# A gated cross-attention and feed-forward block on one core: the second batch's scores in twelve row blocks, the first row maxima sixteen pieces earlier, and two more groups of four texts

## The chip, the core and the metric

The kernel runs on one core of a Trainium2 chip. Its engines are TensorE (PE in the rows; PEld is its weight load), VectorE (DVE), ScalarE (ACT), GpSimd (POOL) and SyncE (SP), which issues most transfers. The metric is the device time of one execution in microseconds; before, it is the median of three runs. On one core there is only that core to wait for.

## The reference, cut to what matters

`x` has 2 batches of 2048 rows and 512 columns, `ctx` 77 text rows for each batch. All is float32.

```python
def xattn(features, text, q_masks, Ws, W, w, b, Wcw, bcw, Wcb, bcb):   # features = layernorm(x)
    txt_proj  = einsum('btd,de->bte', text, Ws)
    feat_proj = einsum('bfd,de->bfe', features, W)
    h   = tanh(txt_proj[:, None, :, :] + feat_proj[:, :, None, :] + b)   # 2 x 2048 x 77 x 512
    rho = einsum('bftd,d->bft', h, w[:, 0]) + (1 - qm)[:, None, :] * NEG
    att = softmax(rho, axis=-1)
    txt_h = einsum('bft,btd->bfd', att, text)
    w_s, b_s = tanh(txt_h @ Wcw.T + bcw), tanh(txt_h @ Wcb.T + bcb)
    return w_s * features + b_s
x = x + tanh(g_xattn) * xattn(layernorm(x), ...)
x = x + tanh(g_ffn) * ffn(layernorm(x), ...)     # gate, up, silu, down; int8-like rounding of x, weights and hidden
```

The cost is in `h`: 161 million tanh values, each then multiplied by `w` and summed over the 512 columns.

## The kernel before, in words

**Pieces.** The 512 columns are four chunks of 128, which lie on the partitions. A piece is one text row `t` with one chunk `e`: `tanh(feat + atxt[:, e, t])` over the rows of one batch, a 128 x 2048 tile for batch 0. TensorE multiplies the tile by a chunk of `w`, which stands as one column in a 128 x 32 weight of zeros, so that the sum over the chunk falls on PSUM row `t % 32` of a block of 32 rows. A tile has four parts of 512 rows of `x`, and each part writes another 32 of the 128 PSUM partitions (a column group of TensorE). Bank `t // 32` holds 32 texts, so three banks hold 77. Batch 1 takes only its first 1536 rows this way (three parts, three column groups, the fourth left out); its last 512 rows come at the end, in units of up to 12 pieces of 128 x 512 summed by VectorE and put through one tanh each.

**Numbers of pieces.** A phase `ph` is one chunk of one batch: 77 pieces; phases 0 to 3 are batch 0, 4 to 7 batch 1. So pieces 0 to 307 are batch 0, 308 to 615 batch 1 (`LAST` = 616), and 616 to 923 the last 512 rows.

**Two ways to a tanh.** Most pieces are a ScalarE `ACTIVATE` (line L814) into one of three ring slots. The others go by fours, called groups here: the sum of the four texts' tanh is written as rational functions of `E = exp(2 feat)`, made once for a phase by ScalarE (`exp_e`, L797). For a group, VectorE makes a polynomial (`x_poly`: L1059, L1062 twice, L1064), its reciprocal (`x_recip`, L1069) and a product with `E` (`x_term`, L1081); GpSimd makes two more products (L693, L695), save for the last group of a batch, where VectorE does (L1087). These four tiles are four pieces for TensorE. `GROUPS` says how many groups each phase has: (3, 4, 3, 4, 4, 4, 4, 3), 29 in all.

**Order.** The code is written out engine by engine. A planner, `make_plan`, runs through assumed costs when the program is built and gives the order of the pieces (`PLAN`) and the piece at which VectorE starts each step of a group (`X_OPS`). All other work is tied to piece numbers: VectorE goes through `for p in range(EARLY, PIECES)` and at each `p` first does the chores of tables such as `MAX0_AT`, `FEAT_COPY_AT`, `QUANT_AT`, `RHO_AT` and then the group steps. TensorE takes the pieces strictly in order, and each waits for its tile; before a piece come its chores (projections L1408, transposes of weights L1533). ScalarE runs at most three tiles ahead, since a slot is free only when its piece is scored:

```python
for p in range(EARLY, LAST):                      # ScalarE
    if p in EXP_E_AT:
        exp_e(EXP_E_AT[p])                        # ph 1: act.wait_ge(first_done, 1)
    if p in ACT_NO:
        act.wait_ge(scored, slot_free(a))
        nc.scalar.activation(slot(a)[...], feat[...], ACT.Tanh, bias=atxt[...])
```

**First maxima.** `row_max` (L957) takes the largest absolute value of each row of the normalised `x` of batch 0, sixteen tiles, at pieces 30, 32, ... 60 (`MAX0_AT`). The last five tiles lie in memory that `E` of phase 1 overwrites, so `exp_e(1)` at piece 57 waits for the last maximum (`first_done`).

**Between batches.** When piece 307 is scored, VectorE copies the three score banks out (`soft_rho`, L1103, at pieces 308 to 310), and batch 1 writes the same banks: the first piece that opens a bank waits for its copy. `add_text` (L1043) makes the sums of the last 512 rows; the first 24 may start when the last group's fourth piece is scored, since they use its memory, and the others when piece 615 is.

## Time and profile before

| What | us |
|---|---|
| median of 3 runs (1340.91 to 1341.83) | 1341.47 |
| the profiled execution | 1341.68 |
| its span, first to last instruction | 1339.8 |
| share of the span busy: PE, DVE, ACT, POOL | 84%, 87%, 87%, 21% |
| batch 0 by pieces (first ScalarE tile to the first score copy) | 49.7 to 551.1 |
| batch 1 by pieces (to the first tanh of the last rows) | 551.1 to 949.7 |

The profiled execution took 1.9 us more than its span and 0.2 us more than the median. Shares of busy time are means over stages; the work after about 1090 us is the feed-forward part, which the change does not touch.

### The profile page before, as it was taken

The numbers are of one execution on the slowest core, as the hardware profiler recorded it, in microseconds if no ns is written. First come the engines' busy times: TensorE is split into PE (matmuls) and PEld (weight loads), VectorE is DVE, ScalarE is ACT, GpSimd is POOL, SyncE is SP. The second block draws the span as 40 slices with busy tenths as digits, with TensorE's granted clock in tenths as the row PEclk, the third lists the DMA queues.
The fourth block names the chain that finished last, engine by engine and source line by source line (L and its number), as shares of the span: only waits on it lengthen the run. The fifth ranks groups of instructions, "written<-read, shape, count | busy, mean of one in ns | idle before, by whom it ended". The sixth has DMA issues, their size and how long they took to land. (4 is left out here: it accounts for less than half of the span.)

```text
span 1339.8 us, 17419 instructions
## 1 busy us (share of the span) xinstructions
PE 1123.9 (84%) x7031; PEld 343.0 (26%) x7053; DVE 1164.4 (87%) x1287; ACT 1163.9 (87%) x776; POOL 279.7 (21%) x239
## 2 busy tenths in 40 slices
PE   7897379897876997799898898898666689999998
PEld 5321012121111221122121221121111154444443
DVE  7699599999999993798979989996699958888776
ACT  4999599998998999989999989889999965554695
POOL 6124522232422220042232222431000000000000
PEclk9999699988998999899999999999898899999999
DMA  6000011110010000000000010000000015633196
GB/s 230 1 16 1 16 32 55 56 32 1 16 32 24 24 1 33 1 0 1 16 16 33 22 44 22 0 1 24 1 0 1 1 32 156 197 81 88 61 362 214
DMA packets 45108, 65.15 MB, mean 49 GB/s; under 512 B 19003, under 2 KB 21067, under 8 KB 45029
## 3 DMA queue, kind: packets, MB, share of 16 engines
q1 hardware_dynamic: 44128, 63.72, 15.0%
q8 instruction: 55, 0.90, 0.3%
q10 hardware_dynamic: 197, 0.32, 0.1%
q14 instruction: 24, 0.20, 0.0%
q0 software_dynamic: 704, 0.01, 0.0%
HBM read 46.20 MB, written 14.16 MB: 45 GB/s over the span
## 5 line engine op out<-in xcount | busy, mean ns | idle before, releaser
L814 ACT ACTIVATE big<-big,atxt 128x2048 f32<-128x2048 f32 (+1 forms) x491 | 829.3, 1773 | 40.1 <-PE ps L1501 39.5
L1501 PE MATMUL ps<-big,wslide 128*32 128x512 f32 x3504 | 518.5, 614 | 133.3 <-ACT big L814 130.4
L1069 DVE RECIPROCAL big<-big 128x1536 f32<-128x1536 f32 (+1 forms) x29 | 327.3, 11287 | 0.2
L1501 PEld LDWEIGHTS ps<-big,wslide 128*32 128x32 f32 x3504 | 95.1, 110 | 504.1 <-ACT big L814 394.7
L1043 DVE TENSOR_SCALAR big<-big,atxt 128x512 f32<-128x512 f32 x308 | 123.6, 478 | 26.8 <-PE ps L1501 24.2
L1634 PE MATMUL ps<-aux,wgu 128*128 128x512 bf16 x666 | 146.0, 379 | 0.7
L1408 PE MATMUL ps<-big,aux 128*128 128x512 f32 x256 | 140.4, 638 | 1.5 <-ACT big L725 1.2
L1501 PE MATMUL ps<-big,xflat 128*32 128x512 f32 x808 | 124.4, 618 | 14.2 <-DVE big L1069 10.2
L820 ACT ACTIVATE big<-big 128x6144 f32<-128x6144 f32 (+1 forms) x27 | 134.7, 5079 | 0.3 <-DVE big L1043 0.3
L1469 PE MATMUL ps<-big,wslide 128*32 128x512 f32 x616 | 89.5, 696 | 43.3 <-ACT big L820 43.3
L865 ACT ACTIVATE aux<-ps,xflat 128x512 f32<-128x512 f32 x88 | 60.3, 687 | 68.8 <-PE ps L1634 65.1
L693 POOL TENSOR_TENSOR big<-big 128x1536 f32<-128x1536 f32 (+1 forms) x14 | 56.5, 4038 | 207.1 <-DVE big L1064 195.2
L1634 PEld LDWEIGHTS ps<-aux,wgu 128*128 128x128 bf16 x680 | 66.5, 98 | 80.0
L1062 DVE SCALAR_TENSOR_TENSOR big<-big,aux 128x1536 f32<-128x1536 f32 (+1 forms) x42 | 82.8, 1971 | 1.5
L1352 DVE SCALAR_TENSOR_TENSOR big<-ps,xflat,aux 128x512 f32<-128x512 f32 x88 | 66.0, 750 | 17.6 <-PE ps L1634 13.4
L1651 PE MATMUL ps<-wd,wgu 128*128 128x512 bf16 x344 | 75.6, 379 | 0.4
L1408 PEld LDWEIGHTS ps<-big,aux 128*128 128x128 f32 x256 | 39.1, 188 | 99.1 <-issue 97.3
L1355 DVE TENSOR_REDUCE xflat<-big 128x1 f32<-128x512 f32 x88 | 60.4, 686 | 3.0
L681 POOL COPY xflat<-aux 128x16 f32<-128x16 f32 x29 | 12.7, 440 | 220.8 <-PE ps L1501 220.8
L695 POOL TENSOR_TENSOR big<-big 128x1536 f32<-128x1536 f32 (+1 forms) x14 | 55.8, 3987 | 1.1
L693 POOL TENSOR_TENSOR big<-big,wd 128x2048 f32<-128x2048 f32 x7 | 32.4, 4631 | 101.1 <-DVE big L1064 101.1
L876 ACT ACTIVATE big<-big,gmax 128x1408 int16<-128x1408 f32 x32 | 46.4, 1460 | 3.5 <-DVE gmax L1315 3.5
(212 smaller groups left out, 986.8 us busy)
## 6 DMA issues: line engine op xcount, KB each, us to landing
aux<-in_x_dram SPq DMA_DIRECT2D x96, 256.0 KB, 2.9
out_dram<-aux SPq DMA_DIRECT2D x32, 256.0 KB, 3.7
hidden_spill<-big SPq DMA_DIRECT2D x6, 768.0 KB, 4.2
big<-hidden_spill SPq DMA_DIRECT2D x6, 768.0 KB, 6.8
wgu<-in_x_dram SPq DMA_DIRECT2D x11, 256.0 KB, 6.1
aux<-in_L_ffn_w_gate_dram SPq DMA_DIRECT2D x11, 256.0 KB, 2.6
aux<-in_L_ffn_w_up_dram SPq DMA_DIRECT2D x11, 256.0 KB, 3.0
aux<-in_L_ffn_w_down_dram SPq DMA_DIRECT2D x4, 704.0 KB, 4.1
```

Source lines behind the costliest of these rows:

```text
L693: nc.gpsimd.tensor_tensor(terms[1][:, 0:width], terms[0][:, 0:width], e, ALU.mult).then_inc(pooled_ready, 1)
L814: nc.scalar.activation(slot(a)[:, 0:WIDTH[bt]], feat[:, ph % 2, 0:WIDTH[bt]], ACT.Tanh, bias=atxt[:, e, bt * T + t:bt * T + t + 1]).then_i ...
L820: nc.scalar.activation(unit, unit, ACT.Tanh).then_inc(tanh_done, 1)
L1043: v.tensor_scalar(ring[:, place(p)], feat[:, home, col:col + 512], atxt[:, e, T + t:T + t + 1], None, ALU.add).then_inc(sums_ready, 1)
L1062: v.scalar_tensor_tensor(d, d, co[k], e, ALU.add, ALU.mult).then_inc(poly_step, 1)
L1069: v.reciprocal(d, d).then_inc(recip_ready, 1)
L1352: v.scalar_tensor_tensor(h_slots[:, rb % SLOTS, i, :], bank(3 + m % 3), sgux[:, i, 1:2], sg[:, m % 2, :], ALU.mult, ALU.mult).then_inc(h_r ...
L1408: last = mm(bank(FB[n % 2]), w_sb[:, k, e * P:(e + 1) * P], xnT[:, k, part * 512:(part + 1) * 512], start=(k == 0), stop=(k == EC - 1), sk ...
L1469: last = mm(bank(LB)[32 * j:32 * j + 32, :], wslide[:, e, 31 - g:63 - g], ring[:, place(p)], start=(e == 0 and g == 0), stop=True, skip_gr ...
L1501: last = mm(bank(k)[32 * part:32 * part + 32, :], rows, piece[:, part * 512:(part + 1) * 512], start=opens, stop=True, skip_group_check=True)
L1634: last = mm(bank(3 * g + m % 3), wgu8[:, 2 * k + g, i * P:(i + 1) * P], xqT[:, rb % 2, k, :], start=(k == 0), stop=(k == EC - 1))
L1651: last = mm(bank(n % 6), hq[:, q % 2, i, j * P:(j + 1) * P], wd[:, i, :], start=(i == 0), stop=(i == IC - 1))
```

## The change

It does four things.

1. `GROUPS` becomes (3, 4, 4, 4, 4, 4, 4, 4): phases 2 and 7 get a fourth group each, so eight pieces go from ScalarE to VectorE and GpSimd. In batch 1 a group's texts are now `j, j + 4, j + 8, j + 12` and no longer four neighbours.
2. `MAX0_AT` starts at piece 14: the sixteen maxima stand at 14 to 44.
3. Batch 1's scores are laid in twelve blocks of 32 rows (three banks by four column groups). Text `t` has family `t % 4`, and its three parts go to blocks `3 * (t % 4)` to `3 * (t % 4) + 2`: column groups 0, 1, 2 or 3, 0, 1 or 2, 3, 0 or 1, 2, 3. Families 1 and 2 write two banks. Masks, mask transfers and the softmax views of batch 1 follow (240 columns instead of 288), and pieces 308 to 311 now open all twelve blocks, so that all three score copies are waited for there.
4. The planner assumes 4.7 and 3.6 us for a GpSimd product instead of 5.7 and 4.4, which places third and fourth terms about one piece earlier.

```diff
-    GROUPS = (3, 4, 3, 4, 4, 4, 4, 3)
+    GROUPS = (3, 4, 4, 4, 4, 4, 4, 4)
...
-        MAX0_AT = {30 + 2 * i: i for i in range(BT)}
+        MAX0_AT = {14 + 2 * i: i for i in range(BT)}
...
+        def blocks(bt, t):
+            if bt == 0:
+                return [(t // 32, part) for part in range(Q4)], t % 32
+            return [divmod((Q4 - 1) * (t % JT) + part, Q4) for part in range(Q4 - 1)], t // JT
+
+        def family(bt, t):
+            return t % JT if bt else t // 32
...
-            poly, recip, prod, pooled = (8.4, 6.5), (12.9, 9.75), (2.25, 1.75), (5.7, 4.4)
+            poly, recip, prod, pooled = (8.4, 6.5), (12.9, 9.75), (2.25, 1.75), (4.7, 3.6)
...
+                    pool.dma_start(maski[32 * part:32 * part + n, k, 0:1], q_mask[0:1, 32 * k:32 * k + n].rearrange("b g -> g b"),
+                                   allow_slow_non_contiguous=True).then_inc(mask_in, 16)
+                    j = (Q4 * k + part) // (Q4 - 1)
+                    n = len(range(j, T, JT))
+                    pool.dma_start(maski[32 * part:32 * part + n, k, 1:2], q_mask[1:2, j::JT].rearrange("b g -> g b"),
...
-                    opens = OPENS[bt, k] == p
+                    opens = OPENS[bt, family(bt, t)] == p
                     if opens and bt:
-                        pe.wait_ge(rho_copied, k + 1)
-                    for part in range(Q4 - bt):
-                        last = mm(bank(k)[32 * part:32 * part + 32, :], rows, piece[:, part * 512:(part + 1) * 512],
+                        pe.wait_ge(rho_copied, homes[-1][0] + 1)
+                    for part, (k, tile) in enumerate(homes):
+                        last = mm(bank(k)[32 * tile:32 * tile + 32, :], rows, piece[:, part * 512:(part + 1) * 512],
                                   start=opens, stop=True, skip_group_check=True)
```

VectorE's instructions from the first polynomial on (the last three rows are the second group's polynomial; `mxn` is the first maxima). Before:

```order
L1059 SCALAR_TENSOR_TENSOR big<-big,aux 128x2048
L1062 SCALAR_TENSOR_TENSOR big<-big,aux 128x2048 x2
L1064 TENSOR_SCALAR big<-big,aux 128x2048
L978 TENSOR_SCALAR atxt<-ps,cols 128x154
L908 TENSOR_SCALAR big<-ps 128x512
L1069 RECIPROCAL big<-big 128x2048
L978 TENSOR_SCALAR atxt<-ps,cols 128x154
L1081 TENSOR_TENSOR big<-big 128x2048
L908 TENSOR_SCALAR big<-ps 128x512
L1059 SCALAR_TENSOR_TENSOR big<-big,aux 128x2048
L1062 SCALAR_TENSOR_TENSOR big<-big,aux 128x2048 x2
L1064 TENSOR_SCALAR big<-big,aux 128x2048
```

The same place in the change (its lines lie 21 to 36 further down: L1090 is the old L1059, L978 the old L957, L1100 the old L1069):

```order
L1090 SCALAR_TENSOR_TENSOR big<-big,aux 128x2048
L1093 SCALAR_TENSOR_TENSOR big<-big,aux 128x2048 x2
L1095 TENSOR_SCALAR big<-big,aux 128x2048
L978 TENSOR_REDUCE mxn<-wgu 128x1 x3
L999 TENSOR_SCALAR atxt<-ps,cols 128x154
L929 TENSOR_SCALAR big<-ps 128x512
L978 TENSOR_REDUCE mxn<-wgu 128x1
L1100 RECIPROCAL big<-big 128x2048
L978 TENSOR_REDUCE mxn<-wgu 128x1 x2
L999 TENSOR_SCALAR atxt<-ps,cols 128x154
L978 TENSOR_REDUCE mxn<-wgu 128x1 x2
L929 TENSOR_SCALAR big<-ps 128x512
```

Four maxima now stand ahead of the first reciprocal and four right behind it; the last comes before the third group's polynomial and no longer after its reciprocal.

VectorE at the change of batches, from the last group's products on (128x1536 is batch 1; L1103 and L1134 are the score copies). Before:

```order
L1087 TENSOR_TENSOR big<-big,wd 128x2048 x2
L1162 TENSOR_REDUCE wsc<-aux 128x2
L908 TENSOR_SCALAR wgu<-ps 128x8x128
L1166 TENSOR_SCALAR wsc<-wsc 128x2
L1168 RECIPROCAL wsc<-wsc 128x2
L1173 TENSOR_SCALAR aux<-aux,wsc 128x512 x2
L908 TENSOR_SCALAR sgu<-wsc 128x2
L1183 TENSOR_SCALAR aux<-aux 128x1024
L908 TENSOR_SCALAR big<-ps 128x512
L1053 TENSOR_SCALAR big<-big 128x1536
```

Those rows are followed by the polynomial, one weight copy, two score copies, the reciprocal and the third score copy. In the change:

```order
L1118 TENSOR_TENSOR big<-big,wd 128x2048 x2
L929 TENSOR_SCALAR wgu<-ps 128x8x128
L1084 TENSOR_SCALAR big<-big 128x1536
L1090 SCALAR_TENSOR_TENSOR big<-big,aux 128x1536
L1093 SCALAR_TENSOR_TENSOR big<-big,aux 128x1536 x2
L1095 TENSOR_SCALAR big<-big,aux 128x1536
L1134 TENSOR_SCALAR big<-ps,negm 128x512 x3
L1100 RECIPROCAL big<-big 128x1536
```

The weight quantising now stands ahead of the last group of batch 0, one weight copy and a polynomial stand between its products and the score copies, and all three copies stand ahead of the reciprocal.

## Rows read from the trace of the kernel before

**Rows 1.** Busy time in four stretches; (x) counts instructions, then clock, DMA.

```profile
49.70:551.10 501.40, 392.92 (x2696) 92.56 (x2696) 444.36 (x267) 471.42 (x252) 145.39 (x122) 0.95 0.07 23
59.20:513.60 454.40, 358.14 (x2453) 84.84 (x2450) 433.49 (x250) 425.38 (x226) 144.87 (x120) 0.95 0.08 24
551.10:916.70 365.60, 330.14 (x1888) 77.29 (x1891) 344.17 (x212) 338.15 (x233) 107.82 (x41) 0.99 0.04 14
551.10:949.70 398.60, 355.62 (x2038) 81.55 (x2038) 354.36 (x237) 371.15 (x255) 107.82 (x41) 0.99 0.05 15
```

**Rows 2.** Timeline of ScalarE: start, duration, group, idle before, releaser.

```profile
118.66 13.36 ACT L814 ACTIVATE big<-big,atxt 128x2048 f32<-128x2048 f32 x7 [0.61 <-PE ps L1501]
149.32 1.91 ACT L797 ACTIVATE wd<-big 128x2048 f32<-128x2048 f32 x1 [17.30 <-DVE mxn L957]
```

**Rows 3.** Timeline of VectorE, start of batch 0 and around the last first maximum.

```profile
59.22 1.23 DVE L1053 TENSOR_SCALAR big<-big 128x2048 f32<-128x2048 f32 x1 [4.16 <-ACT big L797]
...
148.60 0.63 DVE L957 TENSOR_REDUCE mxn<-wd 128x1 f32<-128x512 f32 x1
...
167.86 0.69 DVE L908 TENSOR_SCALAR wgu<-ps 128x1024 bf16<-128x1024 bf16 x1 [16.19 <-PE ps L1533]
```

**Rows 4.** Timeline of VectorE, one group of batch 0.

```profile
172.59 2.35 DVE L1059 SCALAR_TENSOR_TENSOR big<-wd,aux 128x2048 f32<-128x2048 f32 x1
...
181.08 12.95 DVE L1069 RECIPROCAL big<-big 128x2048 f32<-128x2048 f32 x1
...
195.08 2.28 DVE L1081 TENSOR_TENSOR big<-big,wd 128x2048 f32<-128x2048 f32 x1
```

**Rows 5.** Timeline of VectorE, change of batches.

```profile
534.86 0.96 DVE L1053 TENSOR_SCALAR big<-big 128x1536 f32<-128x1536 f32 x1 [16.89 <-ACT big L797]
...
542.35 0.68 DVE L908 TENSOR_SCALAR wgu<-ps 128x1024 bf16<-128x1024 bf16 x1
551.16 1.41 DVE L1103 TENSOR_SCALAR big<-ps,negm 128x512 f32<-128x512 f32 x2 [8.12 <-PE ps L1501]
552.48 9.74 DVE L1069 RECIPROCAL big<-big 128x1536 f32<-128x1536 f32 x1
```

**Rows 6.** Timeline of VectorE, last group of batch 1 and first sums.

```profile
894.67 1.81 DVE L1059 SCALAR_TENSOR_TENSOR big<-aux 128x1536 f32<-128x1536 f32 x1
...
901.28 9.75 DVE L1069 RECIPROCAL big<-big 128x1536 f32<-128x1536 f32 x1
911.12 1.76 DVE L1081 TENSOR_TENSOR big<-big,aux 128x1536 f32<-128x1536 f32 x1
912.98 3.62 DVE L1087 TENSOR_TENSOR big<-big,aux 128x1536 f32<-128x1536 f32 x2
920.68 1.67 DVE L1043 TENSOR_SCALAR big<-big,atxt 128x512 f32<-128x512 f32 x4 [4.08 <-PE ps L1501]
...
951.00 2.46 DVE L1043 TENSOR_SCALAR big<-big,atxt 128x512 f32<-128x512 f32 x6 [20.13 <-PE ps L1501]
```

**Rows 7.** Waits in batch 1: engine line, awaited; us, times, longest.

```profile
ACT big L814 <- PE ps L1501: 27.1, 23, 4.5
DVE big L908 <- PE ps L1408: 13.3, 6, 3.7
```

**Rows 8.** Timeline of TensorE: full-pace scoring in batch 1, and in the last rows.

```profile
615.04 2.75 PE L1501 MATMUL ps<-big,wslide 128*32 128x512 f32 x18
...
1007.93 2.78 PE L1469 MATMUL ps<-big,wslide 128*32 128x512 f32 x24 [0.57 <-ACT big L820]
```

**Rows 9.** Timelines: a GpSimd product, VectorE under it and VectorE without.

```profile
392.35 4.55 POOL L693 TENSOR_TENSOR big<-big 128x2048 f32<-128x2048 f32 x1 [13.71 <-DVE big L1064]
...
378.06 0.53 DVE L952 TENSOR_SCALAR aux<-aux,mean,rstd 128x512 f32<-128x512 f32 x1
...
393.29 3.90 DVE L952 TENSOR_SCALAR aux<-aux,mean,rstd 128x512 f32<-128x512 f32 x1
```

**Rows 10.** Timelines: GpSimd's last mask transfers, and ScalarE's first table.

```profile
17.53 2.06 POOL L627 DMA_DIRECT2D mask_last<-in_mask_BxS_ik_dram  x4
...
27.37 0.21 ACT L735 ACTIVATE ctab<-ctab 128x32 f32<-128x32 f32 x1
```

More of the change, by code:

```diff
@@ L373, in flamingo_gated_block @@
         ROWQ = (Q4, Q4 - 1)
+        SOFT_SHAPE = ((KG, 32), (JT, GB))
         MSTD_AT, SD_AT, SCOL_AT = 520, 536, LAST + 4
@@ L383, in make_plan, with tokens @@
             step, exp_e, clamp = (1.91, 1.49), (1.9, 1.5), (1.25, 1.0)
-            poly, recip, prod, pooled = (8.4, 6.5), (12.9, 9.75), (2.25, 1.75), (5.7, 4.4)
+            poly, recip, prod, pooled = (8.4, 6.5), (12.9, 9.75), (2.25, 1.75), (4.7, 3.6)
             lag, clock, free, pool_free = 2.5, 0.0, 8.0, 0.0
             acts, terms, ops, ends, starts = [], [], [], [], []
+            def tokens(ph):
+                by_block = ph >= EC
+                return [t for t in range(T) if t >= 16 or (t % 4 if by_block else t // 4) >= GROUPS[ph]]
             for ph in range(PHASES):
@@ L390, in make_plan @@
                 clock += exp_e[bt]
-                for t in range(4 * GROUPS[ph], T):
+                for t in tokens(ph):
                     if len(acts) >= EARLY:
@@ L467, in flamingo_gated_block @@
                 POS[g, m] = p
-                OPENS.setdefault((PHASE_OF[g] // EC, 0), p)
+                bt = PHASE_OF[g] // EC
+                OPENS.setdefault((bt, g - GROUP0[PHASE_OF[g]] if bt else 0), p)
         ACT_AT = {a: p for p, a in ACT_NO.items()}
@@ L1006, in masks @@
             def masks():
-                dve.wait_ge(mask_in, 16 * (Q4 * KG + JT))
+                dve.wait_ge(mask_in, 16 * (2 * Q4 * KG + JT))
                 full = T // 32
-                v.tensor_scalar(negm[:, 0:full, :], maski[:, 0:full, :], -NEG, NEG, ALU.mult, ALU.add)
+                v.tensor_scalar(negm[:, 0:full, 0:1], maski[:, 0:full, 0:1], -NEG, NEG, ALU.mult, ALU.add)
                 for part in range(Q4):
                     rows = slice(32 * part, 32 * part + T - 32 * full)
-                    v.tensor_scalar(negm[rows, full:KG, :], maski[rows, full:KG, :], -NEG, NEG, ALU.mult, ALU.add)
+                    v.tensor_scalar(negm[rows, full:KG, 0:1], maski[rows, full:KG, 0:1], -NEG, NEG, ALU.mult, ALU.add)
+                for k in range(KG):
+                    for part in range(Q4):
+                        rows = slice(32 * part, 32 * part + len(range((Q4 * k + part) // (Q4 - 1), T, JT)))
+                        v.tensor_scalar(negm[rows, k, 1:2], maski[rows, k, 1:2], -NEG, NEG, ALU.mult, ALU.add)
                 for j in range(JT):
@@ L1030, in masks @@
                     for part in range(Q4):
-                        rows = slice(32 * part, 32 * part + 4 * size)
-                        shifted_mask = negm[rows, 0, ph // EC:ph // EC + 1]
-                        last = v.tensor_scalar(shifted_mask, shifted_mask, wsum_to[rows, ph:ph + 1], None, ALU.add)
+                        if ph < EC:
+                            spots = [(4 * size, 0, 1)]
+                        else:
+                            first = [k for k in range(KG) if (Q4 * k + part) // (Q4 - 1) < size]
+                            spots = [(4, 0, len(first))]
+                        for high, k0, k1 in spots:
+                            rows = slice(32 * part, 32 * part + high)
+                            shifted_mask = negm[rows, k0:k1, ph // EC]
+                            last = v.tensor_scalar(shifted_mask, shifted_mask, wsum_to[rows, ph:ph + 1], None, ALU.add)
                     last.then_inc(masks_step, 1)
@@ L1103, in soft_rho, with by_tile @@
                 v.tensor_scalar(rho_sb[:, k, :], bank(k), negm[:, k, bt:bt + 1], None, ALU.add).then_inc(rho_copied, 1)
-            def by_tile(t):
+            def by_tile(bt, t):
+                if bt:
+                    return t.rearrange("p (k r g) -> p r k g", k=JT, r=Q4 - 1)[:, :, :, 0:GB]
                 return t.rearrange("p (k r g) -> p r k g", k=KG, r=Q4)
@@ L1119, in soft_sums @@
                 n, nq = Q4 * bt + c, ROWQ[bt]
+                wide = SOFT_SHAPE[bt][0] * SOFT_SHAPE[bt][1]
                 dve.wait_ge(exp_done, n + 1)
-                e3 = e_sb[:, c, 0:nq * KG * 32].rearrange("p (r t) -> p r t", r=nq)
-                cr = crow[:, :, bt, :]
-                v.tensor_tensor(prod[:, :, 0:nq, :], e3.unsqueeze(1).to_broadcast([P, 2, nq, KG * 32]),
-                                cr.unsqueeze(2).to_broadcast([P, 2, nq, KG * 32]), ALU.mult).then_inc(soft_step, 1)
+                e3 = e_sb[:, c, 0:nq * wide].rearrange("p (r t) -> p r t", r=nq)
+                cr = crow_last[:, :, :, :].rearrange("p n j g -> p n (j g)") if bt else crow[:, :, 0, :]
+                products = prod[:, :, 0:nq, 0:wide]
+                v.tensor_tensor(products, e3.unsqueeze(1).to_broadcast([P, 2, nq, wide]),
+                                cr.unsqueeze(2).to_broadcast([P, 2, nq, wide]), ALU.mult).then_inc(soft_step, 1)
                 if n:
@@ L1128, in soft_sums @@
                 dve.wait_ge(soft_step, 3 * n + 1)
-                v.tensor_reduce(block_sums[:, 0:2, 0:nq], prod[:, :, 0:nq, :], AX, ALU.add).then_inc(soft_step, 1)
+                v.tensor_reduce(block_sums[:, 0:2, 0:nq], products, AX, ALU.add).then_inc(soft_step, 1)
                 dve.wait_ge(soft_step, 3 * n + 2)
@@ L1473, in score @@
                         _, ph, t = PLAN[p]
-                        bt, k, g = ph // EC, t // 32, t % 32
+                        bt = ph // EC
+                        homes, g = blocks(bt, t)
                         rows = wslide[:, ph % EC, 31 - g:63 - g]
@@ L1484, in score @@
                         ph = PHASE_OF[n]
-                        bt, k, j = ph // EC, 0, n - GROUP0[ph]
+                        bt, j = ph // EC, n - GROUP0[ph]
+                        t = j if bt else 4 * j
+                        homes, g = blocks(bt, t)
                         if m == 1:
```

17 lines of the change are left out of this document (9 added, 8 removed).

## The prediction, made before the changed kernel was run

> **What bounds the kernel now.** I read the busy times of the two batches first, then the idle rows of ScalarE and VectorE in them, then TensorE's rows where it works without a gap.
>
> The reader is to see that neither ScalarE nor VectorE is the bound throughout: they wait for each other in turn. In batch 0 (501.4 us) ScalarE is busy for 471.4 us and idle for 30.0. VectorE has 433.5 us of work between its first group at 59.2 and the end of its last chores at 513.6, and then 37.5 us with little to do until the score copies at 551.1 [rows 1]. In batch 1 (398.6 us) ScalarE is busy for 371.2 and idle for 27.4; VectorE is busy for 344.2 of the 365.6 us until its last product, and ScalarE then needs another 33 us alone [rows 1].
>
> The largest single idle time of batch 0 is a loop between the two. ScalarE comes to `exp_e(1)` at 118.66 + 13.36 = 132.0 and waits 17.3 us for a first maximum, which VectorE does at 148.6, behind a reciprocal [rows 2, 3]. TensorE gets no tile in that time, so the weight transposes between its pieces come late, and VectorE then waits 16.2 us for them [rows 3]. VectorE's long idle times at the ends (16.9 and 8.1 us around 535 and 551, 20.1 us before 951) are the other side of the same thing: it is done and ScalarE is not [rows 5, 6].
>
> In batch 1 most of ScalarE's idle time is 23 waits, 27.1 us, for a slot that TensorE has not released, and VectorE waits six times, 13.3 us, for projections that stand behind pieces in TensorE's order [rows 7]. Where TensorE has a queue it scores three pieces (nine matmuls of a third of a column each, two records for one) in 2.75 us with its tail, and in the last rows, where following pieces use four column groups, twelve matmuls in 2.78 us [rows 8].
>
> **First maxima.** By row it is the same work, 16 of about 0.65 us [rows 3]. What stands ahead of the last one on VectorE now: a clamp (1.2), polynomials for groups 0 and 1 (8.5 each, 172.59 to 181.08), two reciprocals (12.95 each), a product (2.3), 16 maxima (10.4) and, by my estimate from rows of that kind, some 8 us of small copies [rows 3, 4]. From 59.2 that is 124, and ScalarE, which has the same 42 tiles to make ahead of `exp_e(1)`, is there at 132.0 [rows 2, 3]. The wait goes, with 8 us to spare. VectorE's wait of 16.2 us behind it goes too: it ends its third reciprocal at about 148.5 as before, and TensorE is then already past the transposes.
>
> **The fourth group of phase 2.** VectorE: 8.5 + 12.95 + 2.3 = 23.7 us [rows 4]. ScalarE: four tiles less, 4 x 1.9 = 7.6 us [rows 2]. So VectorE's last chores and products of batch 0 end at 513.6 - 16.2 + 23.7 = 521.1, and ScalarE could end at 49.7 + 471.4 - 7.6 = 513.5 if it never waited [rows 1]. VectorE sets the end: 521, with piece 307 scored near 522, where it was 551.
>
> **Change of batches.** VectorE now does a weight copy (0.7), a polynomial with its clamp (534.86 to 542.35, 7.5) and three score copies (0.7 each) before its first reciprocal of batch 1; it starts that at 521.1 + 0.7 + 7.5 + 2.1 = 531.4, and not at 552.5 [rows 5]. TensorE stands until then, and ScalarE too after three tiles; as VectorE is the later engine, this costs nothing more. Gain up to here: 21.1 us.
>
> **The fourth group of phase 7.** VectorE: 6.6 + 9.8 + 1.8 = 18.2 us [rows 6]; ScalarE: four tiles of 1.47 us less (5.9). VectorE's batch 1 took 552.5 to 916.6, 364.1 us, and takes 18.2 more, less the waits that fall away.
>
> **Twelve blocks.** With all four column groups in use by following pieces, TensorE's queue of three-part pieces should run at the rate of the last rows: 12 matmuls where 9 ran, 0.65 us for a piece and not 0.86 [rows 8]. Where no queue stands, nothing changes, as a tile is scored when it comes. So this shortens only waits for TensorE's queue: at least nothing, at most the 13.3 us of VectorE [rows 7]. Before such a wait some ten pieces stand in the queue (estimate, 8.6 us of pieces), which would end about 2.1 us sooner; six times that is 12.6. VectorE is also less often ahead of TensorE, having more to do. I take 10 us. The Trainium skill's page "TensorE: Matmul & The Clock Gate" (Part 3, The mechanism) says that matmuls start and end strictly in program order; by that a fourth column group is free but must wait for the previous piece's second pass, and I estimate seven steps for four pieces in place of eight now and six at best, 0.75 us. By that the gain is 5 us and not 10, and the sum 1312.5; no row of now shows three-part pieces in turned blocks.
>
> **GpSimd's products.** Two more groups are four more products of 4.6 and 3.5 us. One row shows VectorE at 3.90 us for a form that takes 0.53, in the middle of such a product [rows 9]. Bounds: 0 if none holds VectorE, 4 x 3.4 = 13.6 if each holds one instruction; most products hold none, so I take 3. The Trainium skill ("SBUF — State Buffer", section "SBUF: two separate sides") has VectorE and GpSimd lock one port pair for a whole instruction, the other engine blocked; the row agrees. By the rule alone each product that meets such an instruction holds it, and the sum could be up to 1318.
>
> **Small edits.** Twelve more mask transfers on GpSimd, 2.06 / 4 = 0.5 us each, end its issues at 19.6 + 6.2 = 25.8; ScalarE wants the clamped table behind them at 27.4, so this is hidden by 1.6 us, and costs what exceeds that [rows 10]. VectorE's masks grow by some 1.5 us (estimate) ahead of the 4.2 us it waits for ScalarE [rows 3]. The softmax views of batch 1 get a sixth narrower: under 1 us. Third and fourth terms stand one piece earlier, so TensorE may wait for GpSimd a little: 0 to 2 us, and I take 0.
>
> **The end of batch 1.** VectorE's last product ends at 531.4 + 364.1 + 18.2 + 3 - 10 = 906.7. Before, ScalarE worked 33 us longer. Now the last group's pieces stand at 604 to 610 of 615. TensorE scores 610 about 1 us later, 12 sums and a copy take 5.6 us [rows 6], and ScalarE has up to five tiles left, 7.3 us: it starts the last rows at about 914 and not at 949.7, 35.7 us sooner. As a check, ScalarE alone: busy 371.2, less four tiles saved and three made during the copies (10.3), from 531.4 gives 892, plus 27 us of waits as now 919, or 910 with a third of them gone.
>
> In the last rows VectorE starts its 25th sum some 4 us after ScalarE's first tanh, before 1.3 us (951.0 against 949.7) [rows 1, 6]; about half of the difference is caught up, 1.5 us lost. Nothing else changes behind. Sum: 35.7 - 1.5 = 34, so 1341.7 - 34 = **1307.5 us** by the profiled execution, 1307 by the median.
>
> **Rivals.**
>
> *The blocks bring nothing* (ScalarE and VectorE wait for TensorE as now, since pieces come one by one or the order of matmuls keeps them apart). For it: the gain needs a queue of some ten pieces before each of six waits, which I only estimated. The last product stays at 916.6, the last rows start at 924: 1317.5.
>
> *Everything helps*: all 13.3 us go and GpSimd holds nothing: 1301.
>
> *The wait of batch 0 comes back in another place*: VectorE, with eight maxima now ahead of or right behind its first reciprocal, gives the first groups late, and TensorE and ScalarE stand at those pieces. Against it: the 8 us of slack above; it decides when the early chores take 16 us and not 8. A return of half the 34 us of both engines' waits gives 1307.5 + 17 = 1324.5.
>
> *Slower*: a piece that writes two banks does not run its three matmuls side by side. No row of now shows a piece over two banks. If these pieces, half of batch 1, took 1.72 us, TensorE's busy 355.6 us would become 355.6 + 308 x 0.43 = 488 [rows 1, 8], batch 1 would end at 531 + 488 = 1019 and the kernel at about 1411. It decides from the point where TensorE's work grows by 63 us (949.7 - 531 - 355.6), 0.2 us for a piece. Against it: in the last rows four independent matmuls run side by side, and I see no reason in the rows why the bank should matter.
>
> **Chances and range.** Forecast 0.55 (its own range 1300 to 1314); no gain of the blocks 0.25; everything helps 0.07; the wait comes back 0.08; slower 0.05. A range of 1297 to 1322 takes in the forecast, the second and third, and leaves out the last two, 0.13, and some tails. A measurement of this kernel tells 0.2%, 2.7 us, from no change. All but the last case are faster by far more than that; with a little kept for what I don't see: faster 0.92, same 0.02, slower 0.06.
>
> **What the profile would show.** Right: no ScalarE idle before its second `exp_e`, which stands near 132; no VectorE wait for the first weight transposes; the first score copy near 529; VectorE busy almost without a gap until about 907; matmuls of two pieces starting together in batch 1, 0.65 us for a piece where a queue stands; the first tanh of the last rows near 914, and the part behind as long as now. Wrong: ScalarE waiting longer than 12 us anywhere before 522; TensorE's pieces over two banks spaced by more than 0.86; VectorE's waits for projections still at 13 us, or its held instructions grown by more than 10 us.

## The result, and the profile after

Before, 1341.19 us (median of four, 1340.58 to 1341.83); the change, 1324.41 us (1323.42 to 1324.93): a ratio of 0.9874, 95% interval 0.9857 to 0.9891. The gain is 16.8 us where 34 were forecast. The profiled execution took 1323.92 us, its span 1322.1.

The stretches that answer to [rows 1] (busy times of PE, PEld, DVE, ACT, POOL): the pieces of batch 0 to the first score copy, VectorE from its first group to its last product of batch 0, and batch 1 to VectorE's last product and to the first tanh of the last rows.

```profile
49.70:544.60 494.90, 398.44 (x2696) 94.14 (x2688) 478.14 (x275) 467.02 (x248) 172.91 (x125) 0.95 0.08 23
58.69:535.20 476.51, 382.39 (x2580) 89.41 (x2576) 467.72 (x257) 449.56 (x238) 172.29 (x123) 0.95 0.08 24
544.60:924.00 379.40, 340.31 (x2002) 83.22 (x2005) 359.28 (x219) 355.55 (x244) 111.48 (x44) 1.00 0.04 14
544.60:931.90 387.30, 346.99 (x2044) 85.14 (x2044) 364.76 (x233) 362.74 (x248) 111.48 (x44) 1.00 0.05 16
```

VectorE is now idle for only 8.8 us of batch 0 (476.51 - 467.72), and yet it ends at 535.2 where 521.1 was forecast. ScalarE's timeline shows that the wait of [rows 2] is gone and when the last rows start (949.73 before, 914 forecast):

```profile
130.68 1.90 ACT L818 ACTIVATE wd<-big 128x2048 f32<-128x2048 f32 x1
...
931.90 10.54 ACT L841 ACTIVATE big<-big 128x6144 f32<-128x6144 f32 x2 [0.71 <-DVE big L1074]
```

949.73 - 931.90 = 17.8 us is the whole gain: the profiled executions differ by 1341.68 - 1323.92 = 17.8, so nothing is lost or won behind it.

VectorE's timeline at the last group but two of batch 0, with GpSimd's products from its own timeline below it:

```profile
466.70 1.29 DVE L1095 TENSOR_SCALAR big<-big,aux 128x2048 f32<-128x2048 f32 x1
...
469.10 1.21 DVE L1198 TENSOR_REDUCE wsc<-aux 128x2 f32<-128x1024 f32 x1
470.34 2.41 DVE L1202 TENSOR_SCALAR wsc<-wsc 128x2 f32<-128x2 f32 x1
472.79 0.17 DVE L1204 RECIPROCAL wsc<-wsc 128x2 f32<-128x2 f32 x1
472.99 5.07 DVE L1209 TENSOR_SCALAR aux<-aux,wsc 128x512 f32<-128x512 f32 x2
477.98 12.94 DVE L1100 RECIPROCAL big<-big 128x2048 f32<-128x2048 f32 x1
```

```profile
468.16 4.57 POOL L714 TENSOR_TENSOR big<-big,wd 128x2048 f32<-128x2048 f32 x1 [18.72 <-DVE big L1095]
472.81 4.57 POOL L716 TENSOR_TENSOR big<-big,wd 128x2048 f32<-128x2048 f32 x1
```

A group's two GpSimd products begin when the next group's polynomial ends (468.0) and take 9.2 us. If the reciprocal follows at once, it covers them. Here a weight row's quantising stands between, and some of its instructions are held, that is, they don't end before the product that runs beside them. The scale of two columns takes 2.41 us and not 0.17, until the first product ends at 472.73; the first half of the scaled row takes 4.67 us of the 5.07 and not 0.48, until the second ends at 477.38. The row reduction at 469.10, beside the first product, is not held. The same stands at 505.52 (3.15) and 508.91 (4.66), beside the products of the next group (504.06 to 513.28). Against their usual time the four lose 2.41 + 3.15 - 2 x 0.17 = 5.2 and 4.67 + 4.66 - 2 x 0.48 = 8.4, together 13.6 us. Before, the two rows' quantising lay behind a reciprocal (the first) and behind the last group's products (the second), and nothing of it was held:

```profile
486.22 12.94 DVE L1069 RECIPROCAL big<-big 128x2048 f32<-128x2048 f32 x1
499.08 0.10 DVE L1166 TENSOR_SCALAR wsc<-wsc 128x2 f32<-128x2 f32 x1
...
499.42 0.88 DVE L1173 TENSOR_SCALAR aux<-aux,wsc 128x512 f32<-128x512 f32 x2
...
511.40 0.16 DVE L1166 TENSOR_SCALAR wsc<-wsc 128x2 f32<-128x2 f32 x1
...
511.80 0.88 DVE L1173 TENSOR_SCALAR aux<-aux,wsc 128x512 f32<-128x512 f32 x2
```

The reciprocal at 486.22 ran beside a product (487.91 to 492.50) and took its usual time.

The change of batches on VectorE, which answers to [rows 5]:

```profile
530.46 4.69 DVE L1118 TENSOR_TENSOR big<-big,wd 128x2048 f32<-128x2048 f32 x2
536.55 0.69 DVE L929 TENSOR_SCALAR wgu<-ps 128x1024 bf16<-128x1024 bf16 x1 [1.40 <-PE ps L1572]
...
544.64 2.06 DVE L1134 TENSOR_SCALAR big<-ps,negm 128x512 f32<-128x512 f32 x3
546.62 9.74 DVE L1100 RECIPROCAL big<-big 128x1536 f32<-128x1536 f32 x1
...
920.28 3.62 DVE L1118 TENSOR_TENSOR big<-big,aux 128x1536 f32<-128x1536 f32 x2
```

The order is as forecast, up to the reciprocal 14 to 15 us later than forecast and at the last product (923.90 for 906.7) 17 us. In batch 1 the waits that answer to [rows 7] are (us, times, longest):

```profile
ACT big L835 <- PE ps L1540: 23.4, 24, 4.7
DVE big L929 <- PE ps L1444: 14.2, 7, 4.2
```

VectorE's waits for projections, 13.3 us before, have not shrunk.

### The profile page after: what moved, and what is told of

Read it like the earlier page. It is cut to its first block and busy times, and to the rows that moved or that the text cites. A ratio compares the mean times of both kernels' runs of the same rounds, so it can differ in the third digit from the quotient of the medians.

```text
span 1322.1 us, 17460 instructions
## 1 busy us (share of the span) xinstructions
PE 1123.5 (85%) x7031; PEld 349.9 (26%) x7053; DVE 1211.8 (92%) x1307; ACT 1151.4 (87%) x768; POOL 316.1 (24%) x257
## 5 line engine op out<-in xcount | busy, mean ns | idle before, releaser
L835 ACT ACTIVATE big<-big,atxt 128x1536 f32<-128x1536 f32 (+1 forms) x483 | 816.9, 1774 | 45.5 <-PE ps L1540 44.7
L1540 PE MATMUL ps<-big,wslide 128*32 128x512 f32 x3448 | 529.2, 614 | 102.4 <-ACT big L835 97.1
L1100 DVE RECIPROCAL big<-big 128x1536 f32<-128x1536 f32 (+1 forms) x31 | 350.1, 11293 | 0.3
L1540 PE MATMUL ps<-big,xflat 128*32 128x512 f32 x864 | 165.4, 631 | 30.5 <-DVE big L1100 20.2
L1505 PE MATMUL ps<-big,wslide 128*32 128x512 f32 x616 | 91.5, 709 | 42.7 <-ACT big L841 42.7
L714 POOL TENSOR_TENSOR big<-big 128x1536 f32<-128x1536 f32 (+1 forms) x15 | 61.3, 4085 | 195.4 <-DVE big L1095 188.5
L1093 DVE SCALAR_TENSOR_TENSOR big<-big,aux 128x1536 f32<-128x1536 f32 (+1 forms) x46 | 91.1, 1981 | 1.6
L1540 PEld LDWEIGHTS ps<-big,xflat 128*32 128x32 f32 x864 | 34.0, 112 | 107.6 <-issue 52.7
L716 POOL TENSOR_TENSOR big<-big 128x1536 f32<-128x1536 f32 (+1 forms) x15 | 59.9, 3996 | 1.2
```

The source lines that it names most:

```text
L714: nc.gpsimd.tensor_tensor(terms[1][:, 0:width], terms[0][:, 0:width], e, ALU.mult).then_inc(pooled_ready, 1)
L835: nc.scalar.activation(slot(a)[:, 0:WIDTH[bt]], feat[:, ph % 2, 0:WIDTH[bt]], ACT.Tanh, bias=atxt[:, e, bt * T + t:bt * T + t + 1]).then_i ...
L1093: v.scalar_tensor_tensor(d, d, co[k], e, ALU.add, ALU.mult).then_inc(poly_step, 1)
L1100: v.reciprocal(d, d).then_inc(recip_ready, 1)
L1505: last = mm(bank(LB)[32 * j:32 * j + 32, :], wslide[:, e, 31 - g:63 - g], ring[:, place(p)], start=(e == 0 and g == 0), stop=True, skip_gr ...
L1540: last = mm(bank(k)[32 * tile:32 * tile + 32, :], rows, piece[:, part * 512:(part + 1) * 512], start=opens, stop=True, skip_group_check=True)
```

## The experiments

Each time is the median of four or five executions. The kernel before took 1340.1, 1340.2 and 1339.8 us beside the three sets of experiments and 1341.2 beside the change. Differences from the change are given as they stand; set against its own kernel before, each experiment is 1.0 to 1.4 us slower by comparison. The ratios are against the kernel before, with a 95% interval.

**First maxima alone** (`max0_alone`).

Against the kernel before:

```diff
-        MAX0_AT = {30 + 2 * i: i for i in range(BT)}
+        MAX0_AT = {14 + 2 * i: i for i in range(BT)}
```

> The kernel before with the first maxima moved to pieces 14 to 44 and nothing else. Theory (ScalarE alone sets the end of batch 0 as soon as its 17.3 us wait is gone, since VectorE has some 37 us to spare there): score copies at 551.2 - 17.3 = 534, before the 544.6 of the changed kernel, and batch 1 as it was: 1341.2 - 17 = 1324 us (1321 to 1327), as fast as the whole change. Rival (the wait comes back at other places of batch 0): 1331 or more.

Measured: 1320.81 us (ratio 0.9859, 0.9844 to 0.9874). VectorE's change of batches:

```profile
516.57 0.96 DVE L1053 TENSOR_SCALAR big<-big 128x1536 f32<-128x1536 f32 x1 [16.89 <-ACT big L797]
532.87 1.41 DVE L1103 TENSOR_SCALAR big<-ps,negm 128x512 f32<-128x512 f32 x2 [8.12 <-PE ps L1501]
```

The rival falls: the wait doesn't come back, and the time is just under the expected range. The moved maxima alone bring 19.3 us, where the whole change brings 16.8. The other three parts, as they stand, bring nothing on top and seem to take 2.5 us away; the two intervals overlap (0.9844 to 0.9874 and 0.9857 to 0.9891).

**The old layout of the blocks** (`old_blocks`). All of the change but its third part and the new choice of a group's texts in batch 1, which goes with it.

Against the kernel before:

```diff
-    GROUPS = (3, 4, 3, 4, 4, 4, 4, 3)
+    GROUPS = (3, 4, 4, 4, 4, 4, 4, 4)
...
-        MAX0_AT = {30 + 2 * i: i for i in range(BT)}
+        MAX0_AT = {14 + 2 * i: i for i in range(BT)}
...
-            poly, recip, prod, pooled = (8.4, 6.5), (12.9, 9.75), (2.25, 1.75), (5.7, 4.4)
+            poly, recip, prod, pooled = (8.4, 6.5), (12.9, 9.75), (2.25, 1.75), (4.7, 3.6)
```

> The changed kernel with batch 1's scores in the old layout (three banks, three column groups); groups, first maxima and planner's costs as changed. Theory (the twelve blocks bring nothing, because ScalarE has three ring slots, so that rarely more than three pieces queue, and any two of three following pieces share column groups: 6 steps of 0.43 us for three pieces in both layouts): 1324.4 us, within 2. Rival (the blocks gave their 10 us and something else took them): 1332 to 1336.

Measured: 1327.09 us (0.9897, 0.9880 to 0.9913), 2.7 us above the whole change (3.8 with each against its own kernel before), so neither nothing nor 10 us. TensorE's timelines show why. Two pieces and four pieces without a pause in the changed kernel, then four in this one (two records are one matmul, six records one piece; a piece takes two steps of 0.43 us, in each of which up to four column groups work side by side):

```profile
586.55 1.91 PE L1540 MATMUL ps<-big,wslide 128*32 128x512 f32 x12
...
605.70 3.81 PE L1540 MATMUL ps<-big,wslide 128*32 128x512 f32 x24
```

```profile
605.49 3.80 PE L1501 MATMUL ps<-big,wslide 128*32 128x512 f32 x24
```

Four pieces take the same time in both layouts, three took 2.75 before [rows 8]. In the changed kernel, weight loads and ScalarE's tiles inside that stretch read

```profile
605.70 0.16 PEld L1540 LDWEIGHTS ps<-big,wslide 128*32 128x32 f32 x8 [0.76 <-ACT big L835]
...
608.45 0.15 PEld L1540 LDWEIGHTS ps<-big,wslide 128*32 128x32 f32 x6 [0.89 <-ACT big L835]
```

```profile
606.82 4.51 ACT L835 ACTIVATE big<-big,atxt 128x1536 f32<-128x1536 f32 x3 [1.33 <-PE ps L1540]
```

ScalarE fills a slot again when the first of the three pieces is scored (606.8), so the fourth tile is there at 608.4, and TensorE loads its weights at 608.45, when the third piece is done. A queue of ScalarE's tiles is never longer than three, and three following pieces (column groups 0 1 2, 3 0 1, 2 3 0) all use group 0, so they need six steps in either layout. A longer queue stands only where a piece of a group (`xflat`) joins ScalarE's tiles (`wslide`), and there the blocks do what was forecast. In the changed kernel four pieces start from 881.35 on, six steps of four matmuls side by side, and the fifth at 883.95, 0.65 us for a piece:

```profile
881.35 0.63 PE L1540 MATMUL ps<-big,wslide 128*32 128x512 f32 x3
881.38 0.62 PE L1540 MATMUL ps<-big,xflat 128*32 128x512 f32 x1
...
883.95 0.60 PE L1540 MATMUL ps<-big,xflat 128*32 128x512 f32 x3
```

Such stretches are few: over batch 1, TensorE is busy with scoring for 0.95 us a piece in the changed kernel (290.95 us for the 307 pieces in the trace) and for 0.97 in this one (298.53).

**Blocks without held quantising in batch 0** (`quant_behind_old`). The same with the edit of `quant_behind`, which comes further down.

Against the kernel `old_blocks`:

```diff
-        JOB_AT = (50, 66, 100, 125, 268, 286, 396, 412, 428, 444, 460, 474, 488, 502, 516)
+        JOB_AT = (50, 66, 100, 125, 271, 290, 396, 412, 428, 444, 460, 474, 488, 502, 516)
```

> The kernel quant_behind with batch 1's scores in the old layout. If the blocks are worth the 3 us that old_blocks showed: 1311 to 1312 us. If they are worth nothing: 1308 us. If they are worth the 10 us of the prediction: 1318 us.

Measured: 1311.51 us (0.9785, 0.9772 to 0.9799), 3.1 us above `quant_behind`. VectorE's waits for projections are the same (16.5 and 16.3 us), and the last rows start at 917.35 and 916.51. ScalarE's small exponential behind the last rows, with the wait ahead of it, in `quant_behind` and in the old layout:

```profile
1056.38 0.47 ACT L845 ACTIVATE big<-big 128x320 f32<-128x320 f32 x1 [3.95 <-DVE big L1178]
```

```profile
1059.44 0.47 ACT L824 ACTIVATE big<-big 128x320 f32<-128x320 f32 x1 [4.77 <-DVE big L1142]
```

From the first tanh of the last rows to there it is 139.9 us against 142.1: 2.2 of the 3 us lie in the last rows, where VectorE's softmax views of batch 1 are 240 columns wide and not 288 and take 10.0 us and not 11.4. In the pair of the change and `old_blocks` 1.4 us lie there. So the blocks are worth about 3 us in both pairs, some 1.4 of it in the narrower softmax. How much is left for the scoring stays open: from the first reciprocal of batch 1 to the first tanh of the last rows the profiled executions of one pair differ by 0.4 us (387.2 and 387.7), those of the other by 4.6 (385.3 and 389.9).

**Three groups in phase 2** (`phase2_three`).

Against the change:

```diff
-    GROUPS = (3, 4, 4, 4, 4, 4, 4, 4)
+    GROUPS = (3, 4, 3, 4, 4, 4, 4, 4)
```

> The changed kernel with the fourth group of phase 2 taken back (30 groups). Theory (VectorE sets the end of batch 0 in the changed kernel, ScalarE would be done at 534): score copies near 535 and not at 544.6, and 1314 to 1317 us; no long held weight-quantising instruction in batch 0. Rival (VectorE is not what is late; the group pays for itself by ScalarE's 7.6 us): 1330 to 1333.

Measured: 1322.04 us (0.9864, 0.9850 to 0.9879): neither. Nothing of the quantising was held in batch 0, and the first two copies came at 532.24, near the 535 expected, but the third stood behind the reciprocal, and ScalarE waited:

```profile
532.24 1.41 DVE L1134 TENSOR_SCALAR big<-ps,negm 128x512 f32<-128x512 f32 x2 [8.12 <-PE ps L1540]
533.56 9.74 DVE L1100 RECIPROCAL big<-big 128x1536 f32<-128x1536 f32 x1
543.22 0.65 DVE L1134 TENSOR_SCALAR big<-ps,negm 128x512 f32<-128x512 f32 x1
```

```profile
546.00 15.20 ACT L835 ACTIVATE big<-big,atxt 128x1536 f32<-128x1536 f32 x10 [7.61 <-PE ps L1540]
```

**The copies first** (`copies_first`). That kernel, with the three copies together:

```diff
-                if p in RHO_AT:
+                if p == PER_B:
+                    for k in range(KG):
+                        soft_rho(0, k)
+                elif p in RHO_AT and p >= LAST:
                     soft_rho(*RHO_AT[p])
```

> The kernel phase2_three (1322.0 us where 1314 to 1317 was expected) with all three score copies at piece 308, ahead of the first reciprocal of batch 1. Theory (the twelve blocks make pieces 308 to 311 wait for all three copies; the third stood behind the reciprocal, and TensorE and ScalarE stood for its 9.7 us): third copy near 533 and not at 543, and 1312 to 1315 us. Rival (the fourth group of phase 7 is what brings nothing there, as VectorE becomes the bound of batch 1): 1320 us or more.

Measured: 1313.66 us (0.9804, 0.9790 to 0.9817), 8.4 us less. The copies stand at 532.49 as one row of three, and ScalarE goes from batch 0 to batch 1 without that wait. So the twelve blocks have a price of their own: all three banks must be free at the first four pieces, and a reciprocal ahead of one copy then stops TensorE and ScalarE. In the change as made all three copies lie ahead of it, and the price isn't paid.

**The quantising behind the reciprocals of batch 0** (`quant_behind`).

Against the change:

```diff
-        JOB_AT = (50, 66, 100, 125, 268, 286, 396, 412, 428, 444, 460, 474, 488, 502, 516)
+        JOB_AT = (50, 66, 100, 125, 271, 290, 396, 412, 428, 444, 460, 474, 488, 502, 516)
```

> The changed kernel with the quantising of the fifth and sixth weight rows three and four pieces later, so that on VectorE it comes after a reciprocal and not between a polynomial and it, and lies under no GpSimd product. Theory (four instructions held for 13.6 us in all by two products each are on VectorE's path): they take their usual 0.2 to 0.5 us, the score copies come 10 to 13 us earlier (532 to 535), and the time is 1311 to 1315 us. Rival (ScalarE or TensorE is next to bound batch 0 at once): held instructions gone but 1320 us or more.

Measured: 1308.37 us (0.9767, 0.9752 to 0.9782), 16.0 us below the change (15.0 with each against its own kernel before). The same row's quantising now:

```profile
481.31 0.17 DVE L1202 TENSOR_SCALAR wsc<-wsc 128x2 f32<-128x2 f32 x1
481.51 0.17 DVE L1204 RECIPROCAL wsc<-wsc 128x2 f32<-128x2 f32 x1
481.71 0.88 DVE L1209 TENSOR_SCALAR aux<-aux,wsc 128x512 f32<-128x512 f32 x2
...
529.27 9.74 DVE L1100 RECIPROCAL big<-big 128x1536 f32<-128x1536 f32 x1
```

The edit moves these two rows' steps by three and four pieces, and the planner then puts two reciprocals two or three pieces earlier. The first reciprocal of batch 1 comes at 529.27 and not at 546.62, the last rows start at 916.51 and not at 931.90. Some 2.4 of the 16 us are not the held instructions: the timelines differ by that much already ahead of the edit (one normalising instruction at 344.68 and at 342.24), of which 1.6 is a wait for a transpose at 176 that this run did not have. That leaves about 13.6, the sum of the four held instructions.

**Place or product?** (`dve_twelve`).

Against the change:

```diff
-    POOLED = [g + 1 < NG and PHASE_OF[g] // EC == PHASE_OF[g + 1] // EC for g in range(NG)]
+    POOLED = [g + 1 < NG and g != 12 and PHASE_OF[g] // EC == PHASE_OF[g + 1] // EC for g in range(NG)]
```

> The changed kernel with the second and third product of group 12 made by VectorE and not by GpSimd. The fifth weight row's quantising stays between group 13's polynomial and its reciprocal, but no GpSimd product runs there. Theory (what holds the four instructions is the product beside them, not the place): those of the fifth row take their usual 0.2 and 0.5 us, those of the sixth, under group 13's products, are held as before; VectorE does 4.6 us of products more and is held for 6.4 less: 1321 to 1324 us. Rival (they are slow for their place, as by data that arrives late): the fifth row's are still long, and 1328 us or more.

Measured: 1330.85 us (0.9928, 0.9915 to 0.9940). The durations are as the theory has them, first the fifth row at the same place without a product, then the sixth under one:

```profile
469.71 1.29 DVE L1095 TENSOR_SCALAR big<-big,aux 128x2048 f32<-128x2048 f32 x1
...
472.16 0.17 DVE L1202 TENSOR_SCALAR wsc<-wsc 128x2 f32<-128x2 f32 x1
...
472.57 0.88 DVE L1209 TENSOR_SCALAR aux<-aux,wsc 128x512 f32<-128x512 f32 x2
...
501.23 5.17 DVE L1209 TENSOR_SCALAR aux<-aux,wsc 128x512 f32<-128x512 f32 x2
506.44 4.42 DVE L929 TENSOR_SCALAR sgu<-wsc 128x2 f32<-128x2 f32 x1
```

So the product holds them, and not the place. The time is 7 us above the expected range and in the range of the rival, whose reason is refuted by the rows. Held time in batch 1 is 3 us more than in the change (17.1 and 13.9), and the planner's new order put a polynomial between the second score copy (534.54) and the third (543.35), and ScalarE waited three times at the change (5.1, 4.3 and 6.6 us), as in `phase2_three`; that this makes up the rest wasn't tried by itself.

**Held where VectorE has time to spare** (`held_spare`).

Against the kernel `max0_alone`:

```diff
-        JOB_AT = (50, 66, 100, 125, 268, 286, 396, 412, 428, 444, 460, 474, 488, 502, 516)
+        JOB_AT = (50, 66, 100, 125, 243, 264, 396, 412, 428, 444, 460, 474, 488, 502, 516)
```

> The kernel max0_alone with the quantising of the fifth and sixth weight rows put between a polynomial and its reciprocal, so that GpSimd's products hold it, in a kernel where VectorE waits some 25 us for ScalarE at the end of batch 0. Theory (a held VectorE costs only what exceeds its spare time): 10 to 14 us more of held instructions in batch 0, VectorE's waits at the change of batches shorter by as much, and 1320.8 us within 3. Rival (held time is paid wherever it falls, since groups come late and ScalarE waits for their pieces): 1329 us or more.

Measured: 1334.78 us (0.9962, 0.9948 to 0.9975), 14.0 us above `max0_alone`; held time in batch 0 rose by 14.4 us. My theory falls. VectorE still waits 15.0 + 8.7 us at the change of batches (16.9 + 8.1 in `max0_alone`), and ScalarE has new waits for TensorE:

```profile
440.27 4.52 DVE L1166 TENSOR_SCALAR wsc<-wsc 128x2 f32<-128x2 f32 x1
...
530.75 0.96 DVE L1053 TENSOR_SCALAR big<-big 128x1536 f32<-128x1536 f32 x1 [15.00 <-ACT big L797]
547.05 1.41 DVE L1103 TENSOR_SCALAR big<-ps,negm 128x512 f32<-128x512 f32 x2 [8.72 <-PE ps L1501]
```

```profile
465.45 34.33 ACT L814 ACTIVATE big<-big,atxt 128x2048 f32<-128x2048 f32 x18 [6.82 <-PE ps L1501]
507.07 5.96 ACT L814 ACTIVATE big<-big,atxt 128x2048 f32<-128x2048 f32 x3 [7.29 <-PE ps L1501]
```

6.8 + 7.3 us are about the 14.4 that were held. TensorE waits 12.0 us for VectorE's reciprocals from 395 to 560 us, and 1.2 in `max0_alone`. A group's pieces have a fixed place in the order; when VectorE gives them late, TensorE stands there, and ScalarE three tiles later. VectorE's idle time at the end of the batch can't be used for that.

**The planner's old costs** (`old_costs`).

Against the change:

```diff
-            poly, recip, prod, pooled = (8.4, 6.5), (12.9, 9.75), (2.25, 1.75), (4.7, 3.6)
+            poly, recip, prod, pooled = (8.4, 6.5), (12.9, 9.75), (2.25, 1.75), (5.7, 4.4)
```

> The changed kernel with the planner's old costs of a GpSimd product (5.7 and 4.4), so that third and fourth terms stand about one piece later; the weight quantising stays under the products. Theory (TensorE's order in these places costs nothing): 1324 us, within 2. Rival (the terms that are taken early make TensorE wait for GpSimd): 1320 us or less.

Measured: 1323.78 us (0.9877, 0.9864 to 0.9891): no difference from the change.

**The quantising behind the reciprocals of batch 1 too** (`quant_all`).

Against the kernel `quant_behind`:

```diff
-        JOB_AT = (50, 66, 100, 125, 271, 290, 396, 412, 428, 444, 460, 474, 488, 502, 516)
+        JOB_AT = (50, 66, 100, 125, 271, 290, 396, 412, 430, 449, 468, 490, 510, 529, 545)
...
-        MSTD_AT, SD_AT, SCOL_AT = 520, 536, LAST + 4
+        MSTD_AT, SD_AT, SCOL_AT = 520, 556, LAST + 4
```

> The kernel quant_behind with the quantising of the weight rows of batch 1 moved in the same way, each row's steps to pieces right behind a reciprocal (and the step that needs the last scales from piece 536 to 556). Theory (VectorE is the bound in batch 1 too, and five instructions held there for 13.9 us in all are on its path): none of them is held, and 1295 to 1300 us. Rival (in batch 1 ScalarE, with some 20 us of idle time left, or TensorE is next at once): 1304 us or more.

Measured: 1304.82 us (0.9735, 0.9722 to 0.9748), 3.6 us less and not 8 to 13, a time in the rival's range. No quantising was held, but at piece 520 other small instructions came under products:

```profile
797.80 3.40 DVE L1287 SCALAR_TENSOR_TENSOR ta<-ta 128x32 f32<-128x32 f32 x1
...
801.46 3.34 DVE L1292 SCALAR_TENSOR_TENSOR mstd<-var,rstd 128x32 f32<-128x32 f32 x1
```

6.4 us of the 13.9 went there, and waits for projections rose by 3.4 (16.3 to 19.7). The next kernel moves these.

Against the kernel `quant_all`:

```diff
-        MSTD_AT, SD_AT, SCOL_AT = 520, 556, LAST + 4
+        MSTD_AT, SD_AT, SCOL_AT = 524, 556, LAST + 4
```

> The kernel quant_all (1304.8 us; its weight quantising is held nowhere, but two small statistics instructions at piece 520 came under products and were held for 6.3 us, and waits for projections grew by 4) with these statistics moved to piece 524, behind a reciprocal. Theory (VectorE's held time in batch 1 is on the path, about half of it given back to waits for TensorE): no instruction held in batch 1, and 1300 to 1303 us. Rival (in batch 1 the pieces of TensorE and ScalarE are the bound by now): 1304 us or more.

Measured: 1301.29 us (0.9712, 0.9698 to 0.9725), with nothing held in batch 1. It is the best version, 23 us below the change and 38.5 below the kernel before. Of the 13.9 us of held time in batch 1 half (7.1) is gained; waits for projections have risen to 21.9 us. In batch 0 four other instructions are held in every kernel here: in the change two of the statistics over 128x16 take 4.47 and 4.41 us at 281.87 and 286.59, where such instructions take 0.17 otherwise, and two normalising ones 3.32 and 3.91 instead of 0.48, 14.8 us more in all. No run moved them, so what they cost is not shown.

**Thirty groups with no quantising held** (`thirty_all`). The kernel `quant_all2` with the two edits of `copies_first`.

Against the kernel `quant_all2`:

```diff
-    GROUPS = (3, 4, 4, 4, 4, 4, 4, 4)
+    GROUPS = (3, 4, 3, 4, 4, 4, 4, 4)
...
-                if p in RHO_AT:
+                if p == PER_B:
...
```

> The kernel quant_all2 with three groups in phase 2 (30 in all) and all three score copies at piece 308. Theory (ScalarE sets the end of batch 0 near 533 and VectorE that of batch 1): 5 us slower than quant_all2, as copies_first (1313.7) stands to quant_behind (1308.4), 1305 to 1309 us. Rival (with nothing held VectorE isn't the bound of batch 1, and one group less costs nothing): within 2 us of quant_all2.

Measured: 1304.40 us (0.9733, 0.9720 to 0.9747), 3.1 us above `quant_all2`, between the two expectations: the fourth group of phase 2 is worth 3 us when no quantising is held (5 between `quant_behind` and `copies_first`), and as the change had it, it cost more, 10.7 us between the change and `copies_first`: it moved the quantising under the products.

## Why the prediction missed

The direction was right and the gain half of the forecast; 1324.4 lies above the range of 1297 to 1322.

**Two steps failed**, both terms of the sum. The first is the one on GpSimd's products: "Bounds: 0 if none holds VectorE, 4 x 3.4 = 13.6 if each holds one instruction; most products hold none, so I take 3." Four instructions lost 13.6 us in batch 0 alone, one for each product of two groups, and taking that away gave 16.0 us (`quant_behind`). That the loss equals the upper bound is luck: the bound counts the four products of the two new groups, and the four that held something are products of phase 3, which the kernel before has too and which held nothing there. Over both batches held time grew by 6.8 us and not 3, as one copy (3.7) and batch 1 (3.1) gave some back. I chose near the lower bound by how often products held something before. What decides isn't a frequency but the order on VectorE: what stands between a polynomial and the reciprocal behind it. Between the order before and after, the fourth group of phase 2 had moved two reciprocals behind rows of quantising (`phase2_three` takes it back, and none of those rows is held), and the front of this document says that the quantising now stands ahead of the last group without drawing a price from it. The Trainium skill's page "SBUF — State Buffer" (section "SBUF: two separate sides") has the port pair that VectorE and GpSimd share as an exclusive lock for a whole instruction, taken by a VectorE instruction in a two-port mode or with two SBUF inputs. The rows agree, down to an instruction of 128x2 elements that waits 2.2 us; with the order beside it this rule would have pointed to the four instructions.

The second is the term of the twelve blocks, "I take 10 us": they brought 3, as the bullet on them below says. That `quant_behind` (1308.4) lies next to the 1307 forecast for the change is luck in this respect: the 10 us of the blocks are missing there too, and held time in batch 1 is 13.9 us where the forecast had 17.0 and 3 more.

Of the four signs that were to show the prediction wrong two came: VectorE's waits for projections stayed at 14.2 us, and the four instructions of batch 0 alone were held for more than 10 us. No wait of ScalarE ahead of 522 was longer than 7.3 us, and no piece over two banks took longer than one in a single bank.

The other steps:

- *First maxima.* Right: `exp_e(1)` at 130.68 without a wait (forecast 132), the last maximum done at 118.2 (forecast 124). Alone it brought 19.3 us, where the wait removed was 17.3.
- *The fourth group of phase 2.* The sum for VectorE's last product was 521.1, measured 535.15. Busy time grew by 467.72 - 433.49 = 34.2 us, not 23.7: 13.6 of held quantising, less 3.7 for one copy that was held before (4.03 us) and takes 0.30 now, and 0.6 for a projection copy that stands in this stretch now. The other 4 us are waits for TensorE (8.8 instead of the 4.7 I kept) less 0.5 for the earlier start.
- *Change of batches.* 10.3 us from the last product to the first reciprocal were forecast, and 11.5 measured: 1.4 is a wait for a transpose.
- *Twelve blocks.* "I take 10 us": 3, some 1.4 of it in the softmax. The wrong part is "some ten pieces stand in the queue": the slots allow three of ScalarE's tiles, and three pieces take 6 steps in both layouts; 3.81 us for four pieces is 0.95. The rate of the last rows, 0.65 us a piece, came only in short stretches where a group's pieces stood with ScalarE's. The 5 us that I estimated by the rule of the Trainium skill's page "TensorE: Matmul & The Clock Gate" (Part 3, The mechanism) came nearer, but by the same long queue, so the runs don't bear that estimate out either.
- *Batch 1.* 375.3 us from the first reciprocal to the last product were forecast, 377.3 measured. Two errors meet there: the 10 us of the blocks did not come, and VectorE was held 13.9 us in batch 1 where the kernel before had 17.0 and I added 3. That the sum nearly fits is luck.
- *Last rows.* 7.3 us from the last product to the first tanh forecast, 8.0 measured; the 1.5 us that I let the last rows lose show in `old_blocks` (142.1 us from the first tanh to the small exponential, 140.6 before), and in the change the narrower softmax gives 1.4 of them back (140.7).

Together: 14 us late at the end of batch 0, 1 at the change, 2 in batch 1, 0.7 before the last rows, 1.5 won back: 34 - 16 = 18 us by the profiled execution.

**The rivals.** "The blocks bring nothing" was nearly true in mechanism and not in number; 7 us of the 10 fell away. "The wait of batch 0 comes back in another place" had the number, 1324.5, and not the mechanism: the early chores took no more than forecast, so that match is luck too. Pieces over two banks run at the pace of those over one, so the slower rival falls.

**My theories on the runs.** That held time counts only on an engine without spare time was wrong (`held_spare`). That the fourth group of phase 2 was a loss in itself is wrong too (`thirty_all`); it was a loss by what it displaced.

## What to carry to other kernels

Where one engine's instructions hold another's, write down from the order which instructions of one fall into each span of the other, and give each its price; how often it happened before says nothing about a new order. Where pieces have a fixed order, an engine's idle time at the end of a stage is not room for lateness ahead of it. And a faster rate in a queue is worth what the queue holds: count the slots that feed it first.

## What the runs showed of the hardware

An instruction's length says nothing about how long it is held: `TENSOR_SCALAR` over 128x2 float32 took 2.33 to 4.52 us beside a GpSimd product and 0.17 otherwise (2.33 in `old_blocks`, 4.52 in `held_spare`), and `SCALAR_TENSOR_TENSOR` over 128x32 took 3.40 instead of 0.19 (`quant_all`). The same `TENSOR_SCALAR` over 128x1 was not held: 0.15 us at 779.13 in the change, inside a product from 777.74 to 781.22. Two products in a row let VectorE in between them, and each can hold one instruction. `RECIPROCAL` over 128x2048 (12.94 us), `TENSOR_REDUCE` (1.21) and copies out of PSUM (0.68) ran beside such products at their usual time.
